# Three tile tables instead of two, and chunks of 2, 2, 4, 2, 2 and 4 token tiles, in an attention block with a routed expert layer

## The edit

The chunk of tiles 8 to 11 is cut in two, so that there are six chunks. There are three tables: columns 0 to 3 from the counts after 10 token tiles, 4 to 7 after 12, the other 39 after 16. The first four fetches wait for the first table and the writes of 10 token tiles, the next four for the second and 12, the others for the third and all. GpSimd no longer waits for earlier writes ahead of the second and third chunk; it waits ahead of the fourth, fifth and sixth, and once in the middle of the sixth. The loop's compute still begins behind two tables (`by_q_ready` of 2), and the third is made by VectorE and TensorE in steps 1 to 3 of the loop. The subtraction and exponential for the gates move from ahead of the loop into steps 4 and 5. The order of the work on ScalarE, GpSimd, VectorE and TensorE ahead of the loop is rearranged, and some PSUM banks change. Left out below are the sizes of small buffers, the constants, one semaphore's count and conditions that pick the last table.

```diff
@@ -11,9 +11,10 @@
 NT = TOK // P
 NLD = 4
 TC = NT // NLD
-CHUNKS = ((0, 2), (2, 2), (4, 4), (8, 4), (12, 4))
+CHUNKS = ((0, 2), (2, 2), (4, 4), (8, 2), (10, 2), (12, 4))
 NCH = len(CHUNKS)
-EARLY = NCH - 2
+NR = 3
+EARLY = NCH - NR
 CW = TC * P
 NHALF = 2
 HB = B // NHALF
@@ -23,6 +24,7 @@
 K2 = 2
 Q = (TOK * K2 + E * (P - 1)) // P
 QE = 8
+Q0 = 4
 LN_EPS = 1e-5
 SLOPE = 0.01
 REGION = TOK + P
@@ -35,7 +37,7 @@
 NG = len(GROUPS)
-TABLE_COLS = ((0, QE), (QE, Q))
+TABLE_COLS = ((0, Q0), (Q0, QE), (QE, Q))
 def columns(widths):
...
@@ -193,10 +197,10 @@
         bk = [ctx.enter_context(nc.psum_tensor(f"bank{i}", [P, 512], f32)) for i in range(8)]
         ps_r, ps_l, ps_sr, ps_sl, ps_small = bk[0:2], (bk[7], bk[6], bk[0], bk[1]), bk[2], bk[3], bk[4]
-        ps_chunk = (bk[5], bk[6], bk[0], bk[1], bk[3])
+        ps_chunk = (bk[5], bk[6], bk[0], bk[1], bk[2], bk[3])
         ps_lg, ps_rank = bk[7][:, 0:TC * E], bk[7][:, 128:128 + E * (TC + 1)]
         ps_count = bk[7][:, 128 + E * TC:128 + E * (TC + 1)]
-        ps_table, ps_byq = (bk[4], bk[5]), (bk[2], bk[6])
+        ps_table, ps_byq = (bk[4], bk[4], bk[5]), (bk[6], bk[6], bk[6])
         ps_gate = bk[7][:, 480:480 + E]
         ps_h, ps_x, ps_y = bk[0:2], bk[2], bk[3:5]
         ps_acc = (bk[5], bk[6], bk[7], bk[0], bk[1])
...
@@ -306,25 +310,31 @@
                 sp.dma_start(w2_sb[:, e * F:(e + 4) * F], w2[:, e * F:(e + 4) * F]).then_inc(w_in, 16)
             sp.dma_start(b2_sb[:, :], b2[:, :]).then_inc(w_in, 16)
-            def fetch(q, k, i, part):
-                if known(q) and q == 0:
-                    sp.wait_ge(tiles_ready, 1)
-                    sp.wait_ge(dispatched[0], 16 * K2 * CHUNKS[NCH - 1][0])
-                at = sp.value_load(tile_row[0:1, bass.ds(q, 1)], min_val=0, max_val=E * REGION - P)
-                if not known(q) or q >= DEPTH:
-                    sp.wait_ge(xt_done, q - DEPTH + 1)
-                    sp.wait_ge(dst_ready, q - DEPTH + 1)
+            def address(q):
+                return sp.value_load(tile_row[0:1, bass.ds(q, 1)], min_val=0, max_val=E * REGION - P)
+
+            def fetch(q, k):
+                at = address(q)
+                sp.wait_ge(xt_done, q - DEPTH + 1)
+                sp.wait_ge(dst_ready, q - DEPTH + 1)
                 sp.dma_start(xg[:, k, :], x_rows[bass.ds(at, P), :]).then_inc(x_in[k], 16)
-            for q in range(QE):
-                fetch(q, q % DEPTH, q // DEPTH, 0)
+            sp.wait_ge(tiles_ready, 1)
+            first_at = [address(q) for q in range(DEPTH)]
+            sp.wait_ge(dispatched[0], 16 * K2 * CHUNKS[EARLY + 1][0])
+            for q, at in enumerate(first_at):
+                sp.dma_start(xg[:, q, :], x_rows[bass.ds(at, P), :]).then_inc(x_in[q], 16)
             sp.wait_ge(tiles_ready, 2)
-            sp.wait_ge(dispatched[1], 16 * K2 * CHUNKS[NCH - 1][1])
+            sp.wait_ge(dispatched[1], 16 * K2 * CHUNKS[EARLY + 1][1])
+            for q in range(DEPTH, QE):
+                fetch(q, q % DEPTH)
+            sp.wait_ge(tiles_ready, 3)
+            sp.wait_ge(dispatched[2], 16 * K2 * CHUNKS[EARLY + 2][1])
             with sp.Fori(QE // DEPTH, Q // DEPTH) as i:
                 for k in range(DEPTH):
-                    fetch(DEPTH * i + k, k, i, 0)
+                    fetch(DEPTH * i + k, k)
             for q in range(DEPTH * (Q // DEPTH), Q):
-                fetch(q, q % DEPTH, Q // DEPTH, 0)
+                fetch(q, q % DEPTH)
             for k in range(DEPTH):
                 sp.wait_ge(scattered[k], 16 * len(range(k, Q, DEPTH)))
@@ -421,13 +431,11 @@
                     act.wait_ge(lg_ready, c - 1)
                 nc.scalar.activation(x1t[:, c % 2, 0:k * P], ps_chunk[c][:, 0:k * P], ACT.Copy).then_inc(x1t_copied, 1)
-            low(0); low(1); rel(0); rel(1); col_exp(0); low(2); low(3); row_exp(0); rel(2); spread_low(0); dev1(0)
-            col_exp(1); norm1(0); dev1(1); rel(3); norm1(1); dev2(0); turned(0); dev1(2); norm1(2); turned(1)
-            dev2(1); row_exp(1); norm2(0); turned(2); norm2(1); dev2(2); spread_low(1); norm2(2); dev1(3); norm1(3)
-            dev1(4); turned(3); dev2(3); norm1(4); norm2(3); turned(4); dev2(4); norm2(4)
-
-            act.wait_ge(exin_ready, 1)
-            nc.scalar.activation(exo[:, :, :], exin[:, :, :], ACT.Exp).then_inc(exo_ready, 1)
+            low(0); low(1); rel(0); rel(1); col_exp(0); low(2); low(3); rel(2); row_exp(0); spread_low(0); dev1(0)
+            col_exp(1); norm1(0); dev1(1); rel(3); norm1(1); dev2(0); turned(0); dev1(2); norm2(0); norm1(2)
+            turned(1); dev2(1); norm2(1); dev2(2); row_exp(1); turned(2); spread_low(1); dev1(3); norm1(3); norm2(2)
+            dev1(4); dev2(3); turned(3); norm1(4); dev1(5); norm2(3); turned(4); norm1(5); dev2(4); norm2(4)
+            turned(5); dev2(5); norm2(5)
             held = [act.alloc_register(f"act_bank{k}") for k in range(2)]
@@ -451,8 +459,13 @@
             def step(q, k, i, part):
                 if known(q) and q == 0:
                     act.wait_ge(by_q_ready, 1)
+                if known(q) and q == Q0 - 1:
+                    act.wait_ge(by_q_ready, 2)
+                if known(q) and q == Q0 + 1:
+                    act.wait_ge(exin_ready, 1)
+                    nc.scalar.activation(exo[:, :, :], exin[:, :, :], ACT.Exp).then_inc(exo_ready, 1)
                 if known(q) and q == QE - 1:
-                    act.wait_ge(by_q_ready, 2)
+                    act.wait_ge(by_q_ready, 3)
                     act.wait_ge(gates_ready, 1)
                 if not known(q) or q + 1 < Q:
                     load_w1(q + 1, k + 1)
@@ -521,17 +534,21 @@
                 if c == 0:
                     pool.wait_ge(tags_ready, 1)
                     pool.wait_ge(pads_out, 16)
-                else:
-
-                    pool.wait_ge(dispatched[0], 16 * K2 * t0)
+                r = max(0, c - EARLY)
                 for t in range(t0, t0 + n):
+                    if c == EARLY and t == t0:
+                        pool.wait_ge(dispatched[0], 16 * K2 * t0)
+                    if c > EARLY and t == t0:
+                        pool.wait_ge(dispatched[r - 1], 16 * K2 * (t0 if r == 1 else CHUNKS[c - 1][1]))
+                    if c == NCH - 1 and t == t0 + n // 2:
+                        pool.wait_ge(dispatched[r], 16 * K2 * (n // 2))
                     for k in range(K2 * t, K2 * (t + 1)):
                         nc.gpsimd.indirect_dma_start(x_rows[:, :],
                                                      bass.IndirectOffsetOnAxis(ap=slot[:, k:k + 1], axis=0),
-                                                     x1_rows[:, t, :], None).then_inc(dispatched[c // (NCH - 1)], 16)
-
-            subtract(0); subtract(1); add_beta(0); add_beta(1); add_beta(2); add_beta(3); subtract(2); subtract(3)
-            dispatch(0); dispatch(1); dispatch(2); dispatch(3); dispatch(4)
+                                                     x1_rows[:, t, :], None).then_inc(dispatched[r], 16)
+
+            add_beta(0); subtract(0); add_beta(1); subtract(1); add_beta(2); add_beta(3); subtract(2); subtract(3)
+            dispatch(0); dispatch(1); dispatch(2); dispatch(3); dispatch(4); dispatch(5)
             for q in range(Q):
...
@@ -716,25 +733,29 @@
                 link(nc.vector.tensor_copy(offs[:, r, :], ps_table[r][0:E, 0:2]))
                 iota = views["tile"][0:E, lo:hi]
                 link(nc.vector.tensor_scalar(from_q[:, lo:hi], iota, offs[:, r, 0:1], None, ALU.is_ge))
-                if r == 0:
+                if r < NR - 1:
                     nc.vector.scalar_tensor_tensor(hot[:, lo:hi], iota, offs[:, r, 1:2], from_q[:, lo:hi], ALU.is_lt,
-                                                   ALU.mult, accum_out=done[:, :]).then_inc(hot_ready, 1)
-                    link(nc.vector.scalar_tensor_tensor(base_row[:, r:r + 1], offs[:, r, 0:1], -float(P),
-                                                        views["first_row"][0:E, :], ALU.mult, ALU.add))
+                                                   ALU.mult, accum_out=(done[:, 0:1], taken[:, :])[r]
+                                                   ).then_inc(hot_ready, 1)
                 else:
                     nc.vector.scalar_tensor_tensor(hot[:, lo:hi], iota, offs[:, r, 1:2], from_q[:, lo:hi], ALU.is_lt,
                                                    ALU.mult).then_inc(hot_ready, 1)
-                    link(nc.vector.tensor_tensor(lead[:, r:r + 1], offs[:, r, 0:1], done[:, :], ALU.subtract))
+                if r == 1:
+                    dve.wait_ge(hot_ready, 2)
+                    nc.vector.tensor_tensor(done[:, 1:2], done[:, 0:1], taken[:, :], ALU.add)
+                if r == NR - 1:
                     nc.vector.tensor_tensor(last_row[:, :], cnt[:, r:r + 1], views["end_row"][0:E, :], ALU.add)
-                    link(nc.vector.scalar_tensor_tensor(base_row[:, r:r + 1], lead[:, r:r + 1], -float(P),
```

(90 more changed lines are left out.)

## The program it belongs to

```python
# B, N, D, H = 8, 256, 128, 8; 16 banks (experts), 2 selected, hidden 512
fl = (h @ Wl.T).reshape(b, n, H, HD).transpose(0, 2, 1, 3)
fr = (h @ Wr.T).reshape(b, n, H, HD).transpose(0, 2, 1, 3)
score = einsum('bhnd,d->bhn', leaky(fl), att_l)[:, :, :, None] + einsum('bhnd,d->bhn', leaky(fr), att_r)[:, :, None, :]
ctx = einsum('bhnm,bhmd->bhnd', softmax(score), fr)
y = h + merge_heads(ctx) @ Wf.T
x1 = layernorm(h + layernorm(y) * ln_gamma + ln_beta)

logits = einsum('bsd,de->bse', x1, Wr_gate) + br
probs = softmax(logits)
topv, topi = top_k(probs, 2)
gate = sum(one_hot(topi, 16) * topv[..., None], axis=-2)
hid = relu(einsum('bsd,edh->bseh', x1, W1) + b1)
out = einsum('bse,bsem->bsm', gate, einsum('bseh,ehm->bsem', hid, W2) + b2)
result = layernorm(x1 + out)
```

## Baseline

| | |
|---|---|
| median of 3 runs | 198.56 us (197.45 to 198.91) |
| the profiled execution's own time | 197.68 us |
| its span in the profile | 195.9 us |
| busy in the span: TensorE, VectorE, ScalarE, GpSimd | 157.7, 107.3, 103.0, 90.0 us |
| chain of work that ended last, by engine | PE 54%, DMA 16%, POOL 12%, issue 6%, DVE 6%, ACT 3% |

### Profiler output for the unedited kernel

One profiled execution on the slowest core, in us unless ns is written; L12 is line 12 of the kernel. 1 busy time (PEld: TensorE's weight loads), 2 busy tenths in 40 slices (PEclk: granted clock), 3 DMA queues, 4 the chain that ended last, 5 costly groups with the idle time before them and its releaser, 6 DMA issues.

```text
span 195.9 us, 4884 instructions
## 1 busy us (share of the span) xinstructions
PE 157.7 (81%) x1104; PEld 136.9 (70%) x1105; DVE 107.3 (55%) x548; ACT 103.0 (53%) x278; POOL 90.0 (46%) x100
## 2 busy tenths in 40 slices
PE   0989968996546650699999999999999999991960
PEld 0437338762525650599999999999999999951950
DVE  0225589767596540357666565656657565610382
ACT  2273386444720312155566878787777778520083
POOL 3069220806475674764554545455454545450000
PEclk9999695557655555589999999999999999998797
DMA  4799999992011111422222221222122121007614
GB/s 150 208 326 121 242 427 420 413 412 101 29 53 44 44 42 54 95 75 81 69 67 55 60 67 32 64 68 67 40 71 70 54 76 53 0 2 215 217 54 161
DMA packets 16301, 23.98 MB, mean 122 GB/s; under 512 B 2800, under 2 KB 11640, under 8 KB 15136
## 3 DMA queue, kind: packets, MB, share of 16 engines
q1 hardware_dynamic: 13472, 19.36, 33.1%
q0 software_dynamic: 2528, 4.24, 6.1%
q10 hardware_dynamic: 288, 0.23, 0.4%
HBM read 17.48 MB, written 7.32 MB: 127 GB/s over the span
## 4 chain that ended last, share of the span: by engine, by line
PE 54%; DMA 16%; POOL 12%; issue 6%; DVE 6%; ACT 3%; SPq 2%; POOLq 0%; DVEq 0%; ACTq 0%
PE bank L1110 23%; PE bank L1122 21%; POOL x_rows L529 10%; DMA x_rows<-x_rows,slot 7%; PE bank L1098 3%; DMA con<-consts 3%; DMA h_sb<-y_rows 2%; PE bank L1153 2%; DMA ht_sb<-h_t 2%; PE bank L1157 2%; DMA xg<-x_rows 1%; ACT h_beta L479 1%; POOL leaky L506 1%; PE bank L980 1%; DVE bst L613 1%
## 5 line engine op out<-in xcount | busy, mean ns | idle before, releaser
L540 POOL DMA_INDIRECT y_rows<-yo,dst x47 | 46.1, 982 | 42.6 <-DVE yo L806 41.0
L1110 PE MATMUL bank<-xt,w_now 128*128 128x128 f32 x376 | 51.9, 283 | 0.1
L1122 PE MATMUL bank<-w_sb,hid 128*128 x376 | 49.5, 275 | 0.0
L1110 PEld LDWEIGHTS bank<-xt,w_now 128*128 128x128 f32 x376 | 47.3, 197 | 0.7 <-issue 0.3
L443 ACT ACTIVATE hid<-bank,by_q 128x128 f32<-128x128 f32 x94 | 29.4, 363 | 31.6 <-PE bank L1110 31.5
L1122 PEld LDWEIGHTS bank<-w_sb,hid 128*128 128x128 f32 x376 | 45.7, 192 | 0.0
L529 POOL DMA_INDIRECT x_rows<-x_rows,slot x32 | 31.3, 978 | 27.3 <-DMA x_rows<-x_rows,slot 12.5
L796 DVE TENSOR_SCALAR hid<-bank,by_q 128x128 f32<-128x128 f32 x94 | 30.2, 346 | 2.1 <-PE bank L1110 1.4
L806 DVE TENSOR_TENSOR yo<-bank,b_sb 128x128 f32<-128x128 f32 x47 | 13.7, 291 | 31.8 <-PE bank L1122 31.7
L438 ACT ACTIVATE w_now<-w_sb 128x512 f32 x47 | 29.4, 627 | 1.9 <-issue 1.7
L1098 PE MATMUL bank<-par,xg 128*128 128x128 f32 x47 | 13.3, 284 | 8.7 <-DMA xg<-x_rows 8.7
(11 more groups left out here) (147 smaller groups left out, 203.8 us busy)
## 6 DMA issues: line engine op xcount, KB each, us to landing
w_sb<-w SPq DMA_DIRECT2D x8, 1024.0 KB, 17.7
xg<-x_rows SPq DMA_DIRECT2D x47, 65.0 KB, 1.8
x_rows<-pad_rows SPq DMA_DIRECT2D x1, 1040.0 KB, 11.6
ht_sb<-h_t SPq DMA_DIRECT2D x4, 256.0 KB, 4.0
h_sb<-h SPq DMA_DIRECT2D x4, 256.0 KB, 5.1
b_sb<-b SPq DMA_DIRECT2D x1, 1024.0 KB, 27.9
h_sb<-y_rows SPq DMA_DIRECT2D x4, 256.0 KB, 5.1
ht_sb<-y_rows SPq DMA_DIRECT2D x4, 256.0 KB, 5.7
```

Source lines behind the costliest of these rows:

```text
L540: nc.gpsimd.indirect_dma_start(y_rows[:, :], bass.IndirectOffsetOnAxis(ap=dst[:, q:q + 1], axis=0), yo[:, q % DEPTH, :], None, bounds_chec ...
L1110: ins = nc.tensor.matmul(ps_h[half][:, (c % 2) * P:(c % 2 + 1) * P], w1_now[:, k % 2, c * P:(c + 1) * P], xt[:, k % 2, :], start=True, sto ...
L1122: ins = nc.tensor.matmul(ps_y[k % 2][:, 0:D], hid[:, k % 2, c, :], w2_sb[:, bass.ds(e * F + c * P, P)], start=c == 0, stop=c == FC - 1)
```

## Measured

The kernel now needs 2.6% less time.

The changed kernel takes 193.27 us (median; 192.26 to 195.45) beside 198.37 us for the kernel before in the same comparison: the ratio is 0.974, 95% interval 0.9713 to 0.9767. The profiled execution took 193.72 us with a span of 191.9 us. Medians and spreads here are of all executions; a few of them, of either kernel, came out over 1.5% above their kernel's fastest, and ratios and intervals leave these out.

The account below looks back on a forecast made before the run. GpSimd's 32 routed writes and their hand-over waits were taken to bound the stretch ahead of the loop; of 9 us earlier begin, 3.3 to 4.3 would last: 198.56 - 3.8, about 194.8 us, range 191.8 to 198.4.

Parts of the forecast that it names:

- GpSimd's writes bound the stretch ahead of the loop: Ahead of the loop, GpSimd's 32 indirect writes, 1.27 us apart, with waits of 3.21 us at hand-overs, set the pace.
- without the two waits the third chunk is bound by its slots: GpSimd's third chunk: slots of tiles 4 to 7, written at 48.2, bound it; eight writes from 48.4 end at 57.3.
- The last write was forecast at 85.4: GpSimd's last twelve writes with three hand-overs run to 85.4, so it is free for scatters no earlier than before.
- The loop would begin at about 71.8: Loop's start: after the awaited write at 64.3 it can begin at about 71.8 instead of 80.7.
- that the second table be there by about 71: Condition for the early loop start: the second table, in a longer VectorE chain, is ready by about 71.
- Not all of the early start reaches the end: Inside the loop: of the 9 us earlier begin, only 3.3 to 4.3 us remain from tile 4's result on.
- tile 4's result waiting for the first scatter: Four-deep output buffer: tile 4's result waits for scatter 0, started near 87, landed 90.2; before, 93.5.
- the fetch of tile 8: In the loop, tile 8 too is fetched only behind the last routed write; no size given.
- The third table falls into slack: Third table, its bias part alone 1.89 us of TensorE at the lower clock, fits slack left by the loop's stall.
- The strongest way to lose: More half-clock chunk chains delay slots and second table several us; the loop's stall brings back the lower clock: about 201 us.

## Review

### Why the prediction was right in direction and range, and which terms were off

The prediction was 194.8 us (191.8 to 198.4), 3.8 less than before; measured were 193.27 us, 5.1 less than the 198.37 beside it. The main cause of the gain is the removal of two waits in GpSimd's chain of routed writes: with only these two waits removed from the kernel before it took 193.94 us in one comparison and 193.59 us in another (4.2 and 4.5 less than the kernel before; the ratios are 0.9835 and 0.9729), and with only these two put back the changed kernel took 198.32 us beside 198.18. Without them the 24th write, the last one that the loop's first fetch waits for in the kernel before, started at 69.08 instead of 73.16, and the eighth expert tile after the first, tile 8, was turned (transposed, its first step on TensorE) at 90.79 instead of 95.07.

Step by step:

- **GpSimd's writes bound the stretch ahead of the loop, and without the two waits the third chunk is bound by its slots (the row numbers that it writes to).** Right. The prediction had the third chunk's writes begin at 48.4; they began at 47.58, behind a wait of 2.13 us for the slots. The slots came 0.9 us earlier than before (47.04 + 0.26 against 48.2), which the prediction had not counted. The last write was forecast at 85.4 and started at 83.86: 0.8 us of that from the slots, the rest from hand-overs that took 3.33, 3.08, 3.09 and, in the middle of the last chunk, 2.64 us where 3.2 was assumed for each. In a second trace of the changed kernel the last write started at 83.14. The kernel with that middle wait taken out as well started its last write at 81.92 and turned tile 8 2.3 us earlier.
- **The loop would begin at about 71.8.** Mis-sized by nearly 3 us: its first matmul came at 68.96. From the last write that it waits for to that matmul were 5.3 us (63.62 to 68.96), not the 7.54 read from the kernel before. The new code reads the first addresses before it waits for the writes, so the first fetch comes 2.46 us behind that write (63.62 to 66.08) instead of 3.44 (73.16 to 76.60), and it no longer turns tile 1 ahead of tile 0's matmuls (68.03 to 68.96 from turning to matmul, instead of 78.60 to 80.70). Both stand in the diff; the prediction took the old distance over. These are 2.2 us of the miss; the rest is that write, forecast at 64.3. The prediction's condition, that the second table be there by about 71, was met: its last copy ended at 67.27 (67.12 + 0.15), ahead of the turning of tile 0. The miss did not reach the end, since the loop waits later anyway.
- **Not all of the early start reaches the end.** Right, and the heart of it. Of 11.7 us at the loop's first matmul 5.5 are left at tile 8 (95.07 before, 89.59 after), because tile 8 is fetched only behind the last routed write, and TensorE idles 1.99 us for it. The prediction put this gain at 3.3 to 4.3 us, too small mainly by the 1.5 us of the last write: with a last write at 85.4 and the measured 5.73 us from there to tile 8 the gain would have been 4.0 us. It worked its sum out from another gate, tile 4's result waiting for the first scatter to free an output buffer, forecast at 90.2, which gives the 3.3; for the 4.3 it has no sum. That wait was there, but the result came at 87.76 (93.48 before): the scatter started at 85.29, not near 87, and the result followed that start by 2.5 us, not 3.2. Alone it would have let tile 8 be turned at about 88.3 (an estimate from tile 7's copy, which ended at 88.25), and the fetch of tile 8, which the prediction named without a number, was the later gate.
- **The third table falls into slack.** Right, but only while the fetch of tile 8 is the later gate. The prediction gave this work no cost; the steps up to tile 8 became longer by 3.35 us: with the loop begun some 6 us later and the writes left alone, they took 19.82 us instead of 16.47, tile 8 waited for no fetch, and the kernel took 198.24 us, no gain at all. About 0.8 us of the 3.35 is a longer time at the 1.2 GHz level and not the moved work (an estimate: where that level ended about 5.4 us behind the turning of tile 0, much as in the kernel before with 5.7, the same steps took 19.03 us).
- **The strongest way to lose** was that more chunks would bring slots and second table several us later, and that the stall inside the loop would bring the lower clock back. Neither came. The slots of tiles 4 to 7 were 0.9 us earlier, the second table was in time. In a table of stretches of the changed kernel, which gives for each the busy time of the engines and then TensorE's granted clock, the granted clock is 1.00, the 2.4 GHz level, from 76 us on, through the stall of 87 to 90 with TensorE busy for 1.01 of 3 us:

```profile
core 0: us, PE busy (x) PEld busy (x) DVE busy (x) ACT busy (x) POOL busy (x), PEclk, DMA share, GB/s
...
71.00:76.00 5.00, 4.52 (x29) 4.17 (x28) 2.17 (x11) 2.28 (x6) 2.41 (x3) 0.64 0.18 42
76.00:87.00 11.00, 10.85 (x92) 10.24 (x91) 6.93 (x36) 5.34 (x15) 7.43 (x8) 1.00 0.25 69
87.00:90.00 3.00, 1.01 (x10) 0.82 (x9) 1.83 (x9) 0.26 (x2) 2.39 (x3) 1.00 0.27 70
90.00:95.00 5.00, 5.00 (x44) 4.74 (x43) 3.22 (x15) 2.81 (x7) 3.10 (x4) 1.00 0.39 103
```

Where the rest went between the traces: tile 8 is 5.5 us earlier, but the loop's last expert matmuls end 4.8 us earlier (167.55 against 172.37), and the span is 4.0 us shorter. The first difference fits the moved gates: in the step after, ScalarE waits for them before it copies the next expert's weights, which shows as a slower step behind tile 8 (turnings at 91.55 and 93.86, 2.3 us apart instead of 1.9):

```profile
90.31 0.18 DVE L807 TENSOR_TENSOR g<-exo,g 128x16 f32<-128x16 f32 x1
...
91.07 0.63 ACT L446 ACTIVATE w_now<-w_sb 128x512 f32 x1 [3.81 <-DVE g L807]
```

The second lies behind the loop: the granted clock of the last 16 us was 0.71 in this execution and 0.82 in that of the kernel before. No run isolates either.

What the change comes to is the later of two bounds at tile 8. With the waits alone removed the loop is the later one (90.79, while the writes would have allowed 86.8); with the whole change the writes are (89.59, while the loop would have come at 87.60, where TensorE ran out of other work). With the wait in the middle of the last chunk removed too, the two nearly meet (87.27 and 87.03), and the kernel took 191.31 us. That is why the third table, which brings the loop's begin forward by another 6.5 us (tile 0 turned at 68.03 instead of 74.48), adds little: side by side on one chip the waits alone gave a ratio of 0.9729 (0.9649 to 0.9809) and the whole change 0.9732 (0.9673 to 0.9791). In that pair's traces tile 8 was turned 2.0 us and the last expert matmuls ended 1.5 us earlier with the whole change, so a small part of the gain may be the third table's; the times can't show it.

A wait for the landing of a write costs what the trace shows between the last write's start and its landing, here 2.3 to 2.6 us at the later hand-overs and then about 0.8 us until the next write. The Trainium skill, "DMA: Bandwidth & Descriptors", section "Rules for kernel authors", advises for the overlap of a DMA with compute to issue the DMA early and "wait on its semaphore late". The two removed waits are such a case, as GpSimd now waits for these writes only ahead of the fourth chunk, and this case's runs agree, with 4.2 and 4.5 us.

### What to carry to other kernels

Where a loop is started early on part of its data, look for the first step that needs the rest (here tile 8), work out for it the two times, the data's arrival and the loop's own arrival, and value each part of a change by what it does to the later one. Take away waits between transfers that need no order among each other before rebuilding the stages around them: one condition gave, within the intervals, as much as the whole change. A distance read between two events of the old trace (last write to first matmul) holds only if the diff leaves alone all that stands between them.

### What was not expected of the hardware

The wait for the first chunk's writes cost far more than the others: 5.59 us of idle ahead of the second chunk in the kernel before and 5.58 with the waits put back, against 2.1 to 2.4 at the later hand-overs. In the chain of waits of the kernel before the landings behind the four hand-overs took 5.76, 2.60, 2.51 and 2.41 us. The long one ends at 44, just where the loads of the weights and biases end: from 34 to 44 us the DMA engines are busy throughout in the kernel before (share 1.01, 413 GB/s), from 44 to 60 they are nearly free (0.17, 61 GB/s). A small write waited for in that stretch cost about 3 us more than later ones; that the weight loads are what delays it fits, but no run took them away.
